# Attention and expert layer on eight cores: shorter normalisation chain, VectorE masking for three of four groups, nine homes, and another order of work

### What does this kernel compute?

```python
x = L0_attn_hidden_states                       # (1, 2048, 128)
xn = _layernorm(x, axis=-1)
# attention: 16 query heads, 4 key/value heads of 64, causal
q = (xn @ Wq.T), k = (xn @ Wk.T), v = (xn @ Wv.T)
scores = q . k * 64 ** -0.5 + causal
out = softmax(scores) . v @ Wo.T
# experts: 8 of 128x128 and a shared one, the 2 best of the gate's softmax
probs = softmax(t @ gate_w + gate_b);  topk_p, topk_i = top_k(probs, 2)
h = gelu(t @ w1 + b1);  y = h @ w2 + b2
x = x + attention(xn) + (combine . y + shared)
```

### Which lines change?

- Masks: the matmul of identity and mask stays for group 0 alone. For groups 1 to 3 VectorE adds the mask and takes the maximum in one instruction (tensor_tensor_reduce) on the last chunk of each row block, 24 of them. Its elementwise output goes to an unused buffer, and each waits until the reduction before it is finished.
- Layernorm: the square root reads the variance directly, with epsilon as its bias, the Newton step is one instruction shorter, and the steps are spread: the own tiles' factors end among the statistics of the first quarter, those of the second quarter lie as events H between other work. The scaling of the second quarter (Z1) goes from GpSimd to VectorE.
- The gate's softmax and top-2 go as ten events T between other work instead of in one piece.
- Nine homes for the exp's output instead of eight; the ninth lies over the normalised rows once they are transposed. A second buffer for the copies that GpSimd subtracts from.
- The maxima's transposes have 65 columns instead of 128.
- ORDER is another sequence.

```diff
 NEG = -1e30
 BIG = 3e38
-LN = 8
...
 LNDVE = 3
-NP = 8
+NP = 9
 
 WARM = 18
 
...
+PE_MASKED = (0,)
...
-    L0 L1 X-1 Q0.0 Z1 L2 X0 Q0.1 K0.0 W J0.0 I0.0 Q0.2 Q0.3 G M0.0.0.0 X1 M0.1.0.0 M0.0.1.0 M0.1.1.0 F0 I0.1
-    K0.1 M0.0.2.0 J0.1 Q1.0 M0.1.2.0 M0.0.3.0 M0.1.3.0 F1 F2 M0.0.2.1 F3 F4 I0.2 M0.1.2.1 M0.0.3.1 M0.1.3.1
-    I0.3 V0.0 R0.0 T R0.1 Q1.1 I1.0 V0.1 L3 S0.0 V1.0 K1.0 S0.1 K1.1 J1.0 V1.1 S1.0 M1.0.0.0 S1.1 J1.1 S2.0
-    M1.1.0.0 M1.0.1.0 M1.1.1.0 Z2 M1.0.2.0 S2.1 M1.1.2.0 S3.0 M1.0.3.0 X2 M1.1.3.0 S3.1 M1.0.2.1 S4.0 I1.1
...
+    L0 L1 X-1 L2 Q0.0 X0 H0 I0.0 H1 H2 Q0.1 K0.0 Q0.2 H3 H4 W Q0.3 Z1 J0.0 X1 I0.1 G M0.0.0.0 M0.1.0.0 M0.0.1.0
+    F0 M0.1.1.0 I0.2 K0.1 M0.0.2.0 Q1.0 T0 J0.1 F1 M0.1.2.0 M0.0.3.0 M0.1.3.0 F2 M0.0.2.1 I0.3 F3 F4 M0.1.2.1
+    T1 T2 M0.0.3.1 M0.1.3.1 T3 V0.0 Q1.1 T4 R0.0 I1.0 R0.1 T5 T6 K1.0 L3 V0.1 V1.0 S0.0 K1.1 T7 J1.0 V1.1 I1.1
+    T8 T9 M1.0.0.0 S0.1 S1.0 S1.1 J1.1 M1.1.0.0 M1.0.1.0 A0 M1.1.1.0 S2.0 M1.0.2.0 S2.1 M1.1.2.0 S3.0 M1.0.3.0
+    S3.1 M1.1.3.0 S4.0 M1.0.2.1 Z2 X2 M1.1.2.1 S4.1 A1 Z3 B1 C A2 M1.0.3.1 K0.2 M1.1.3.1 P0 V2.0 R1.0 R1.1 J0.2
...
-        prob_mask = all_masks[:, MK:]
-        whole = sb("whole", [P, W])
-        ident_r, mask_r = sb("ident_r", [P, P], f32r), sb("mask_r", [P, MK], f32r)
+        all_masks = sb("all_masks", [P, 2 * MK + BLK])
+        score_mask, prob_mask = all_masks[:, 0:2 * MK], all_masks[:, 2 * MK:]
...
+        mask_r, ident_r = k_hl[:, KV - 1, S - MK:S], k_hl[:, KV - 1, S - MK - P:S - MK]
...
         def probs(u):
 
             g = STEPS[u][0]
             if u in FIRST:
                 return acc[:, g % 2]
             n = RING.index(u) % NP
-            if n < NP - 2:
+            if n < NP - 3:
                 return pT[:, n]
-            return wq_sb[:, :, :] if n == NP - 2 else w1_pad[:, 0:2 * W].rearrange("p (e c) -> p e c", e=2)
+            if n == NP - 1:
+                return x_sb[:, NO + 2 * CH:XT, :].rearrange("p (e t) d -> p e (t d)", e=2)
+            return wq_sb[:, :, :] if n == NP - 3 else w1_pad[:, 0:2 * W].rearrange("p (e c) -> p e c", e=2)
 
...
                 kind = e[0]
-                if kind == "Z":
-                    if e[1] == 1:
-                        pool.wait_ge(ln_step, LN * LNDVE)
-                    else:
-                        pool.wait_ge(ln_pool, 6)
+                if kind == "Z" and e[1] > 1:
+                    pool.wait_ge(ln_pool, 6)
                     if lows:
...
+            act.wait_ge(consts, 9)
+            nc.scalar.activation(ident_r, ident[:, :], ACT.Copy).then_inc(mask_ready, 1)
             for e in ORDER:
                 kind = e[0]
-                if kind == "L" and e[1] < LNDVE:
+                if kind == "W":
+                    act.wait_ge(masks_in, 16)
+                    nc.scalar.activation(mask_r, score_mask[:, MK:2 * MK], ACT.Copy).then_inc(mask_ready, 1)
+                if kind == "H" and e[1] == 0:
+                    act.wait_ge(ln_step, LN + 2)
+                    nc.scalar.activation(std[:, LNPARTS[2]], mv[:, LNPARTS[2], 1], ACT.Sqrt,
+                                         bias=eps[:, :]).then_inc(std_ready, 1)
+                if kind == "L" and e[1] < 2:
                     k = e[1]
-                    act.wait_ge(ln_step, LN * k + 3)
-                    nc.scalar.activation(std[:, LNPARTS[k]], vare[:, LNPARTS[k]], ACT.Sqrt).then_inc(std_ready, 1)
+                    act.wait_ge(*((ln_step, LN * (k - 1) + 2) if k else (own_step, 2)))
+                    nc.scalar.activation(std[:, LNPARTS[k]], mv[:, LNPARTS[k], 1], ACT.Sqrt,
...
+            def own_and_first_statistics():
+
+                tiles, now = LNPARTS[0], LNPARTS[1]
+                dve.wait_ge(x_in[0], 16)
+                for t in range(NO):
+                    last = spread(t)
+                last.then_inc(own_step, 1)
+                dve.wait_ge(own_step, 1)
+                for t in range(NO):
+                    last = nc.vector.bn_aggr(mv[:, t, :], stats[:, t, :])
+                last.then_inc(own_step, 1)
+                dve.wait_ge(own_step, 2)
+                nc.vector.tensor_scalar(vare[:, tiles], mv[:, tiles, 1], EPS, -0.5, ALU.add, ALU.mult).then_inc(own_step, 1)
+                dve.wait_ge(std_ready, 1)
+                nc.vector.reciprocal(r0[:, tiles], std[:, tiles]).then_inc(own_step, 1)
+                dve.wait_ge(own_step, 4)
+                nc.vector.tensor_tensor(r1[:, tiles], r0[:, tiles], r0[:, tiles], ALU.mult).then_inc(own_step, 1)
+                dve.wait_ge(x_in[1], 16)
+                spread(now.start)
+                dve.wait_ge(own_step, 5)
+                nc.vector.tensor_tensor(std[:, tiles], r1[:, tiles], vare[:, tiles], ALU.mult).then_inc(own_step, 1)
+                spread(now.start + 1)
+                dve.wait_ge(own_step, 6)
+                nc.vector.scalar_tensor_tensor(out=rstd[:, tiles], in0=std[:, tiles], scalar=1.5, in1=r0[:, tiles],
+                                               op0=ALU.add, op1=ALU.mult).then_inc(own_step, 1)
+                spread(now.start + 2)
+                spread(now.start + 3).then_inc(ln_step, 1)
+                dve.wait_ge(ln_step, 1)
+                for t in range(now.start, now.stop):
+                    last = nc.vector.bn_aggr(mv[:, t, :], stats[:, t, :])
+                last.then_inc(ln_step, 1)
+                dve.wait_ge(own_step, 7)
...
+            def factor_step(k, n):
 
                 tiles = LNPARTS[k]
-                dve.wait_ge(ln_step, LN * k + 2)
...
-                dve.wait_ge(ln_step, LN * k + 7)
-                nc.vector.tensor_tensor(rstd[:, tiles], r0[:, tiles], r1[:, tiles], ALU.mult).then_inc(ln_step, 1)
-                dve.wait_ge(ln_step, LN * k + 8)
+                done = LN * (k - 1) + 2 + n
+                if n != 1:
+                    dve.wait_ge(ln_step, done)
+                if n == 0:
+                    nc.vector.tensor_scalar(vare[:, tiles], mv[:, tiles, 1], EPS, -0.5, ALU.add, ALU.mult).then_inc(ln_step, 1)
+                if n == 1:
+                    dve.wait_ge(std_ready, k + 1)
+                    nc.vector.reciprocal(r0[:, tiles], std[:, tiles]).then_inc(ln_step, 1)
+                if n == 2:
+                    nc.vector.tensor_tensor(r1[:, tiles], r0[:, tiles], r0[:, tiles], ALU.mult).then_inc(ln_step, 1)
+                if n == 3:
+                    nc.vector.tensor_tensor(std[:, tiles], r1[:, tiles], vare[:, tiles], ALU.mult).then_inc(ln_step, 1)
+                if n == 4:
+                    nc.vector.scalar_tensor_tensor(out=rstd[:, tiles], in0=std[:, tiles], scalar=1.5, in1=r0[:, tiles],
+                                                   op0=ALU.add, op1=ALU.mult).then_inc(ln_step, 1)
 
...
+            def gate(n):
+
+                if n == 0:
+                    dve.wait_ge(lg_ready, 1)
+                    nc.vector.reduce_max(gmax[:, :], lg[:, :, :], AX.X).then_inc(gate_step, 1)
+                if n == 1:
+                    dve.wait_ge(gate_step, 1)
+                    nc.vector.tensor_tensor(lg[:, :, :], lg[:, :, :], gmax[:, :, None].broadcast_to([P, NO, E]),
+                                            ALU.subtract).then_inc(gate_step, 1)
...
                 if kind == "L":
                     k = e[1]
-                    statistics(k)
-
-                    if k < LNDVE:
-                        factors(k)
                     if k == 0:
+                        own_and_first_statistics()
                         normalise(range(NO), xno)
+                    if k > 1:
+                        statistics(k)
                     if k == 1:
+                        for n in range(5):
+                            factor_step(k, n)
+                        dve.wait_ge(ln_step, LN)
                         normalise(chunk(0), x_sb[:, NO:NO + CH, :])
+                if kind == "H":
+                    factor_step(2, e[1])
+                if kind == "Z" and e[1] == 1:
+                    dve.wait_ge(ln_step, 2 * LN)
...
-                    nc.vector.reduce_max(dst, bank(e)[:, 0:w], AX.X).then_inc(pre_used, 1)
+                    if k < len(chunks) - 1 or g in PE_MASKED:
+                        nc.vector.reduce_max(dst, bank(e)[:, 0:w], AX.X).then_inc(pre_used, 1)
+                    else:
+                        dve.wait_ge(masks_in, 16)
+                        dve.wait_ge(pre_used, n - 1)
+                        nc.vector.tensor_tensor_reduce(out=junk[:, 0:w], in0=bank(e)[:, 0:w],
+                                                       in1=score_mask[:, 2 * MK - w:], scale=1.0, scalar=NEG,
+                                                       op0=ALU.add, op1=ALU.max, accum_out=dst).then_inc(pre_used, 1)
...
-                    pe.wait_ge(*((xn_ready, c + 2) if c < 1 else (xn_pool, c)))
+                    pe.wait_ge(*((xn_ready, c + 2) if c < 2 else (xn_pool, c - 1)))
                     for t in range(NO if c < 0 else CH):
...
-                    if k == len(max_chunks(b)) - 1:
```

(149 more changed lines are left out.)

59 lines of the change are left out of this document (20 added, 39 removed).

### Where does the old version spend its time?

How to read it: one execution, slowest core, us unless ns; L and a number is a source line. 1 busy time by engine, 2 the same in 40 slices (tenths; PEclk the granted TensorE clock), 3 DMA queues, 4 the chain that set the end, 5 groups by cost and what they waited for, 6 DMA issues and landing times.

```text
span 148.6 us, 2370 instructions; the slowest of 8 cores (147.4 to 148.6 us)
## 1 busy us (share of the span) xinstructions
PE 140.9 (95%) x786; PEld 98.2 (66%) x786; DVE 109.6 (74%) x249; ACT 76.2 (51%) x114; POOL 70.2 (47%) x66
## 2 busy tenths in 40 slices
PE   4978999998999999999999999999999999999983
PEld 4954778767786658584578638569694385776342
DVE  1685889885994879996567868888944368999551
ACT  4034799999469722250368535615473029564030
POOL 2002506008998898506890069999899500000000
PEclk9999999999999999999999999999999999999999
DMA  4899603035203030000003000030000000000000
GB/s 57 218 308 304 232 4 71 0 79 148 62 0 71 0 71 2 4 0 0 0 0 69 6 0 2 0 71 4 0 0 0 4 0 0 0 18 0 0 4 18
DMA packets 3757, 6.79 MB, mean 46 GB/s; under 512 B 665, under 2 KB 1314, under 8 KB 3746
## 3 DMA queue, kind: packets, MB, share of 16 engines
q1 hardware_dynamic: 3746, 6.64, 17.0%
HBM read 3.85 MB, written 0.13 MB: 27 GB/s over the span
## 4 chain that ended last, share of the span: by engine, by line
PE 77%; DVE 15%; DMA 4%; issue 1%; ACT 1%; SPq 0%; DVEq 0%
PE od L951 20%; PE st L938 11%; PE st L939 11%; DVE part L730 8%; PE free L885 6%; DMA x_sb<-in_x 4%; PE od L885 3%; PE free L863 3%; PE free L915 3%; PE od L975 3%; PE free L960 3%; PE free L871 2%; DVE k_hl L716 2%; PE free L897 2%; PE od L863 1%
## 5 line engine op out<-in xcount | busy, mean ns | idle before, releaser
L492 POOL TENSOR_TENSOR acc<-acc,pT 128x1024 f32<-128x1024 f32 (+7 forms) x24 | 37.7, 1573 | 17.9 <-PE od L951 8.5
L730 DVE TENSOR_REDUCE part<-free 128x1 f32<-128x512 f32 (+1 forms) x49 | 29.6, 629 | 7.5 <-PE free L885 4.3
L587 ACT ACTIVATE pT<-st 128x1024 f32<-128x1024 f32 (+1 forms) x24 | 23.4, 989 | 22.8 <-PE st L939 22.8
L938 PE MATMUL st<-q_hh,k_hl 128*128 128x512 f32 (+4 forms) x96 | 33.8, 357 | 0.0
L939 PE MATMUL st<-q_lm,k_h 65*128 65x512 f32 (+4 forms) x96 | 30.3, 342 | 0.0
L951 PE MATMUL od<-pT,v_sb 128*64 128x512 f32 (+7 forms) x136 | 22.2, 459 | 0.0
L938 PEld LDWEIGHTS st<-q_hh,k_hl 128*128 128x128 f32 x96 | 18.2, 190 | 5.1 <-issue 2.5
L939 PEld LDWEIGHTS st<-q_lm,k_h 65*128 65x128 f32 x96 | 18.2, 189 | 2.5 <-issue 0.5
L885 PE MATMUL free<-k_hl,q_hh 128*128 128x512 f32 (+1 forms) x49 | 19.1, 413 | 0.7 <-issue 0.4
L730 DVE TENSOR_REDUCE part<-od 128x1 f32<-128x512 f32 (+1 forms) x24 | 15.6, 651 | 2.4 <-PE od L885 1.1
L951 PEld LDWEIGHTS od<-pT,v_sb 128*64 128x64 f32 x136 | 8.7, 137 | 12.7 <-issue 11.1
(11 more groups left out here) (163 smaller groups left out, 234.2 us busy)
## 6 DMA issues: line engine op xcount, KB each, us to landing
k_h<-k_hl SPq DMA_DIRECT2D x16, 128.0 KB, 2.3
x_sb<-in_x SPq DMA_DIRECT2D x4, 256.0 KB, 7.6
w_sb<-in_w1b SPq DMA_DIRECT2D x1, 580.5 KB, 8.5
w_sb<-in_w SPq DMA_DIRECT2D x1, 576.0 KB
wq_sb<-in_wq SPq DMA_DIRECT2D x2, 256.0 KB, 7.0
wo_sb<-in_wo SPq DMA_DIRECT2D x1, 512.0 KB, 9.7
q_hh<-q_hh SPq DMA_DIRECT2D x2, 256.0 KB, 3.6
wkvg_sb<-in_wkvg SPq DMA_DIRECT2D x1, 264.0 KB, 5.9
```

Of the source, the lines that this page charges most:

```text
L492: pool.tensor_tensor(total, total, probs(u)[:, :, at:at + w], ALU.add).then_inc(pool_added, 1)
L587: nc.scalar.activation(probs(u)[:, :, lo:], st[u % 2][:, :, lo:], ACT.Exp, scale=SCALE).then_inc(exp_ready, 1)
L730: nc.vector.reduce_max(dst, bank(e)[:, 0:w], AX.X).then_inc(pre_used, 1)
L938: mm(dst, k_hl[:, kv, keys], q_hh[:, kv, cols], start=True, stop=False)
```

### How fast was the old version?

| what | value |
|---|---|
| time, median of 3 runs | 149.92 us (149.85 to 150.3) |
| the profiled execution | 150.44 us, span of its slowest core 148.6 us |
| spans of the 8 cores | 147.4 to 148.6 us, granted clock 0.995 to 1.000 |
| TensorE busy | 140.9 us (95%), 786 matmul records |
| TensorE weight load busy | 98.2 us (66%) |
| VectorE busy | 109.6 us (74%) |
| ScalarE busy | 76.2 us (51%) |
| GpSimd busy | 70.2 us (47%) |
| chain that ended last, by engine | PE 77%, DVE 15%, DMA 4%, issue 1%, ACT 1% |
| TensorE's longest waits | 1.9 us for GpSimd's identity, 0.9 us for the last scaled output |

### Faster or slower?

The edit saved 1.4% of the run time.

The changed kernel takes 147.93 us (147.31 to 148.0, 4 runs) against 149.88 us (149.83 to 150.3) for the kernel before: ratio 0.9857, 95% interval [0.9834, 0.9881], 2.1 us faster. The profiled spans of its cores are 144.8 to 145.7 us.

The account below looks back on a forecast made before the run. TensorE and VectorE were taken to bind by turns. The terms -2.9 - 0.15 + 1.2 - 0.4 - 0.2 made about -2.4 us, -1.6 us after losing a third to new waits: 148.3 us, between 146.6 and 150.0 us.

Parts of the forecast that it names:

- 24 mask matmuls are 2.9 us of TensorE's pace, about half stays: Groups 1 to 3: 24 mask matmuls leave TensorE, 0.12 us each, 2.9 us; 1.2 us comes back where VectorE sets the pace.
- bound by turns: Where the change acts: TensorE without idle time over most of the span, VectorE as full in the first passes.
- a third for new waits: Whole sum: of about -2.4 us a third is lost to new waits, leaving -1.6 us.
- A masked reduction costs VectorE 0.15 us more: Fused mask and maximum on VectorE: waiting for the reduction before costs about 0.15 us each, 3.6 us over 24.
- Half of it falls where VectorE sets the pace: First passes: about half of the masked reductions lie where VectorE binds; TensorE's saving is lost, some 1.2 us returns.
- Start: 0.4 us gained: Second quarter: scaling moves to VectorE, 3.12 to about 1.11 us, transposes start over 1 us earlier; net 0.4 us gained.
- Narrower transposes: 0.15 us: Transposes of maxima: narrower ones may give 0.3 us, of which half is counted.
- Spread gate and ninth home: 0.2 us: Gate steps spread between other work and a ninth home for exp's output fill small gaps, 0.2 us.
- The way to the other side: Fused instruction costs 0.5 us more each, 12 us on VectorE, half on the path: about 153 us; slower overall 0.17.

### Why was the prediction right in its time and wrong in its sum?

The prediction was 148.3 us, between 146.6 and 150.0, faster at 0.70; 147.93 us was measured. The time came out, the working did not, and that the two agree is partly luck.

- **The main cause.** The gain of 2.1 us has two parts. With all of the change but the masks, which stayed on TensorE, the kernel took 149.1 us (ratio to before 0.9922, 1.2 us): that is the new order of the work, the shorter start and the small rest, not parted from each other in this run. Moving the masks to VectorE in that kernel gave the other 1.0 us. It pays only in the new order: with the whole changed code in the order of before, the kernel took 151.6 us, more than the 149.9 before, and with the masks moved and nothing else it took 153.5 us (ratio 1.0199, 3.0 us), of which 1.8 us show in the median core and the rest in cores whose clock fell. The traces say why: in the new order with the masks on TensorE, VectorE held 1 to 4% of the chain of work that ended last, so it had room; in the kernel before it held 10 to 17%, and with the masks added in the old order 13 to 21%.
- **"24 mask matmuls are 2.9 us of TensorE's pace, about half stays."** The pace is right: over all mask matmuls of the trace before, the next one starts 0.12 us behind (the median). TensorE's busy time fell by 1.9 us (140.9 to 139.0). But the worth was made a fixed share of that pace. It was 1.0 us in the new order and less than nothing in the old one. The step that failed is reading two engines as "bound by turns" and then adding the terms: which of them binds is set by the order, and the sum took the order as given. The reading was loose too: around 95 us VectorE was 80% busy (15.99 of 20 us) while TensorE was full (20.00 of 20), so there it did not bind. The prediction priced the order at nothing beyond 0.2 us for the gate and the home, and took off a third for new waits.
- **The sum does not follow its own words.** For the half of the masks where VectorE sets the pace it says that TensorE's saving is lost and VectorE's 3.6 us come in: that is 1.4 us of saving gone and 1.8 us added. It took back 1.2 us only. By its own words the sum is -2.9 + 1.4 + 1.8 - 0.15 - 0.4 - 0.2, about -0.4 us, or 149.5 us. As written it gave the masks -1.7 us, where 1.0 us was measured, and all the rest -0.75 us, where 1.2 us was measured; the two misses go opposite ways.
- **"A masked reduction costs VectorE 0.15 us more."** Too small for one that stands right behind another reduction. Two fused instructions on 512 columns in a row start 0.87 us apart (61.44 and 62.31 us in the trace after) and plain ones 0.60, so it is 0.27 us, of which 0.17 us is a wait on the reduction before it and 0.08 us the accumulator's read. But only 10 of the 24 show that wait: 1.7 us of waits and 2.0 us of reads make about 3.7 us, an estimate from the trace after, and the prediction's 3.6 us in all was near. The assumption that the fused instruction itself lasts as long as a plain one held (0.69 us each). The Trainium skill, VectorE: DVE Perf Modes, section "Two Vector instructions with no wait between them", says that an operation which also writes out its accumulator is two instructions; by that rule the trace agrees, 0.69 us and then 0.08.
- **"Half of it falls where VectorE sets the pace."** Right in direction: with the wait in front of the fused instruction relaxed by a second output buffer, the 1.7 us of waits were gone and the stretch between the maxima of groups 1 and 3 took 59.2 instead of 59.8 us by the traces, about a third of them. The whole kernel took 147.3 us, which its interval doesn't part from the change.
- **"Start: 0.4 us gained."** Borne out as far as the traces go: the second quarter's transposes start 1.4 us earlier, and of that 0.5 us is left when the maxima of group 0 are complete (27.12 us before, 26.64 after). VectorE is not what holds it up there: between 17 and 26 us of the trace after TensorE is busy 9.00 of 9 us and VectorE 8.48. How much of the 0.5 us reaches the end is not shown.
- **"Narrower transposes: 0.15 us."** No row stood behind this term, and they gave nothing. One transpose starts 0.11 us behind the other before and after (the median), a matmul of them takes 272 ns before and 273 after, and its weight load 136 and 138 ns.
- **"Spread gate and ninth home: 0.2 us."** Mis-sized for the gate. Put in one piece behind the first transpose of the maxima, it left VectorE waiting 2.79 us for ScalarE's exp and TensorE 2.31 us for the keys, and the kernel took 152.9 us. That run shows what a bad place costs, not what the old one did: before, in one piece but ahead of 1.8 us of other work in ScalarE's queue, the wait was 0.41 us. The home is worth nothing that can be measured (147.6 us with eight).
- **The clock was not in the sum, and belongs to it.** The change keeps TensorE at full clock in its trace, as the kernel before did. Four other arrangements of nearly the same work did not (the masks alone, the old order, the new order with the old one behind it, and the gate in one piece). Behind waits of TensorE for VectorE, in three of them 0.3 to 0.5 us and then 0.2 and in the fourth 2.3 us, the granted clock fell on some cores to 0.50 (1.2 GHz) for some 3 to 7 us, and such a core ended 0.6 to 3 us behind its neighbours. As the time is that of the slowest core, one is enough. The Trainium skill, TensorE: Matmul & The Clock Gate, section "HAM oscillation — how this bites in real kernels", describes waits for a DMA, longer than any of these, that throttle the engine, so that the work after them starts cold. On the cold work the traces agree, 0.31 us for a matmul of 320 columns at 1.00 and 0.47 at 0.50. That waits this short bring it about is argued only from what comes ahead of the fall: other cores had the same waits and kept their clock.
- **The way to the other side**, a fused instruction that costs 0.5 us more and gives about 153 us, didn't occur. The same masks in the old order gave 153.5 us all the same, by another way, the order and the clock.

What stays open: the loss of the old order is spread (1.3 us by the maxima of group 1, 1.2 more by those of group 2, 0.8 more by group 3's first exp), and only the early part and the gate were tried by themselves. With the new order up to the maxima of group 1 and the old one behind it, the kernel took 152.3 us, part of it clock, so the late part has a share; which events in it carry it is not shown. The share of the shorter chain of factors was not run by itself, and neither was the changed code in the old order with the masks on TensorE, which would part the order's share from it.

### What carries over to other kernels?

Where two engines are both nearly full, work moved from one to the other has no fixed price: judge it under more than one order, since here the same move was +3 us in the old order and -1 us in the new one. In these traces the share of the chain that ended last told which engine had room. Count what a fused instruction waits for and its accumulator's read, not its duration alone, and count how many of them really wait. Short dependent chains that cross engines belong between other work on both engines, and a wait of TensorE should be charged with the clock that it may lose on the slowest core.

### What was not expected of the hardware?

- TensorE's granted clock fell to 0.50 on some cores and stayed at 1.00 on others, in one execution of one kernel with nearly the same waits. With the masks alone moved, core 1 fell and ended at 151.5 us, and core 5, with waits of 0.40 and 0.21 us in the same place, stayed and ended at 149.8. What decides it between cores is not shown.
- Taking a matmul's weights from 128 to 65 columns changed neither the weight load (136 to 138 ns) nor the matmul (272 to 273 ns) nor the pace (0.11 us from start to start).
